# Stacking the last 42 hidden channels' three products into one contraction in a two-layer transformer kernel

## What was changed

The host writes the last 42 rows of `w2` two more times below themselves, into rows that held zeros. In chunk 5 of the loaded weights, partitions 0 to 41, 42 to 83 and 84 to 125 so hold the same rows. A DMA from SBUF to SBUF puts their low part in place of the high part in partitions 42 to 83, once for each layer. For every item, two more such DMAs put a second copy of the high part of the gated channels into partitions 42 to 83 and the low part into partitions 84 to 125. One product over 126 partitions then is the sum of the three, and `feed(c, d, 5)` does two matmuls in place of six. TensorE waits for both copies before it, and one zero fill is gone.

```diff
+            second, third = slice(TAIL, 2 * TAIL), slice(2 * TAIL, 3 * TAIL)
+
+            def tail_weights(layer):
+                sp.wait_ge(w_lo, WEIGHT["w20" if layer == 0 else "w21"])
+                sp.dma_start(w2_hi[second, FC - 1].bitcast(F32), w2_lo[second, FC - 1].bitcast(F32)).then_inc(tail_w, 16)
+
+            def tail_hi(d):
+                sp.wait_ge(dve_hghi, at(d, FC, FC))
+                sp.dma_start(hg_hi[second, FC - 1].bitcast(F32), hg_hi[0:TAIL, FC - 1].bitcast(F32)).then_inc(tail_load, 16)
+
+            def tail_lo(d):
+                sp.wait_ge(pool_hglo, at(d, FC, FC))
+                sp.dma_start(hg_hi[third, FC - 1].bitcast(F32), hg_lo[0:TAIL, FC - 1].bitcast(F32)).then_inc(tail_load, 16)
+
+            tail_weights(0)
             sp.wait_ge(x1_store, 16 * SEQS)
             sp.wait_ge(y_store, 16 * SEQS)
 
             def run_l(g, layer=None):
                 a, b, c, d, par = l_roles(g)
+                if isinstance(d, int) and d == SEQS:
+                    tail_weights(1)
+                if isinstance(d, int) and d == 0:
+                    sp.wait_ge(zero_made, 2)
+                if d is not None:
+                    tail_hi(d)
+                    tail_lo(d)
                 if has_next(a):
                     sp.wait_ge(pe_xt, at(a, 1, 1))
...
                 pe.wait_ge(dve_hghi, at(d, FC, k + 1))
                 pe.wait_ge(pool_hglo, at(d, FC, k + 1))
+                if k == FC - 1:
+                    pe.wait_ge(tail_load, at(d, 32, 32))
+                    if isinstance(d, int) and d % SEQS == 0:
+                        pe.wait_ge(tail_w, 16 * (d // SEQS + 1))
+                    products = ((hg_hi, w2_hi),)
+                else:
+                    products = ((hg_hi, w2_hi), (hg_hi, w2_lo), (hg_lo, w2_hi))
                 for t in range(NT):
                     rows = slice(t * P, t * P + P)
-                    for j, (s, m) in enumerate(((hg_hi, w2_hi), (hg_hi, w2_lo), (hg_lo, w2_hi))):
+                    for j, (s, m) in enumerate(products):
                         mm = pe.matmul(pb[:, 7, t * D:t * D + D], s[:, k, rows], m[:, k],
-                                       start=(k == 0 and j == 0 and t == 0), stop=(k == FC - 1 and j == 2 and t == NT - 1))
+                                       start=(k == 0 and j == 0 and t == 0), stop=(k == FC - 1 and t == NT - 1))
...
-            nc.gpsimd.memset(hg_hi[:, FC - 1].bitcast(F32), 0.0)
-            nc.gpsimd.memset(hg_lo[:, FC - 1].bitcast(F32), 0.0).then_inc(zero_made, 1)
+            nc.gpsimd.memset(hg_hi[:, FC - 1].bitcast(F32), 0.0).then_inc(zero_made, 1)
...
+    w2 = rows_padded(L0_ffn_w2, FC * P)
+    for copy in (1, 2):
+        w2[:, HID + (copy - 1) * TAIL:HID + copy * TAIL] = w2[:, HID - TAIL:HID]
```

More of the change, by code:

```diff
@@ L248, in build @@
         x1_store, y_store = sem("x1_store"), sem("y_store")
+        tail_w, tail_load = sem("tail_w"), sem("tail_load")
         stats_seen, scores_seen = sem("stats_seen"), sem("scores_seen")
@@ L1616 @@
         "w1": w1_p.reshape(LAYERS, D, W1C * P), "b1": b1_p,
-        "w2": rows_padded(L0_ffn_w2, FC * P), "b2": np.asarray(L0_ffn_b2),
+        "w2": w2, "b2": np.asarray(L0_ffn_b2),
         "rope": rope_tables(), "mask": masks(), "ident": identities(),
```

## The computation

```python
def _layer(x, wqkv, qs, ksc, wo, lg, lb, w1, b1, w2, b2):
    ...
    h = shift_token(x)
    mu = h.mean(-1, keepdims=True)
    var = h.var(-1, keepdims=True)
    h = (h - mu) / jnp.sqrt(var + 1e-05) * lg + lb
    h = h @ w1 + b1
    a, g = jnp.split(h, 2, axis=-1)
    h = a * jax.nn.gelu(g, approximate=False)
    x = x + h @ w2 + b2
    return x
```

## The kernel as it stood

| what | before |
|---|---|
| median time | 1540.19 us (1538.37 to 1541.11, 3 runs) |
| the profiled execution: time, span | 1538.19 us, 1536.4 us |
| TensorE busy, share of the span | 1456.6 us, 95% |
| VectorE busy | 1132.7 us, 74% |
| ScalarE busy | 939.0 us, 61% |
| GpSimd busy | 746.6 us, 49% |
| share of TensorE in the chain that ended last | 77% (VectorE 12%) |
| share of line 756 (`feed`) in that chain | 9% |
| mean granted TensorE clock | 0.983 |

### Its profile

How to read it: one execution, slowest core, us unless ns; L and a number is a source line. 1 busy time by engine, 2 the same in 40 slices (tenths; PEclk the granted TensorE clock), 3 DMA queues, 4 the chain that set the end, 5 groups by cost and what they waited for, 6 DMA issues and landing times.

```text
span 1536.4 us, 33772 instructions
## 1 busy us (share of the span) xinstructions
PE 1456.6 (95%) x11936; PEld 1292.5 (84%) x11936; DVE 1132.7 (74%) x3102; ACT 939.0 (61%) x2670; POOL 746.6 (49%) x571
## 2 busy tenths in 40 slices
PE   4999999868999999999999899999999999999997
PEld 3888888746888899988888788888888888888887
DVE  3766666456787788777778778878878787878874
ACT  2766666435666666666666566666666666666662
POOL 1111211145666666565555555555555555555652
PEclk9999999889999999999999999999999999999999
DMA  6211111200000000000000100101000000000000
GB/s 195 102 61 44 51 59 36 90 21 22 22 22 22 22 22 20 20 20 22 26 21 22 53 28 22 29 28 29 29 29 29 27 27 27 27 27 28 28 29 22
DMA packets 37148, 56.05 MB, mean 36 GB/s; under 512 B 5616, under 2 KB 18752, under 8 KB 37056
## 3 DMA queue, kind: packets, MB, share of 16 engines
q1 hardware_dynamic: 37056, 54.85, 11.2%
HBM read 38.06 MB, written 16.78 MB: 36 GB/s over the span
## 4 chain that ended last, share of the span: by engine, by line
PE 77%; DVE 12%; issue 4%; ACT 4%; SPq 1%; DMA 1%; POOL 1%; DVEq 0%; ACTq 0%; POOLq 0%
PE pb L486 33%; PE pb L756 9%; PE pb L708 6%; PE pb L770 6%; PE pb L739 5%; PE pb L723 4%; PE pb L794 4%; PE pb L547 2%; PE pb L535 2%; PE pb L585 2%; PE pb L589 2%; DVE p_t L1353 2%; DVE r_cos L1318 2%; DVE n_sq L1304 1%; DVE p_t L1339 1%
## 5 line engine op out<-in xcount | busy, mean ns | idle before, releaser
L1530 POOL TENSOR_TENSOR n_inv<-n_cl,half_neg 128x16 f32<-128x16 f32 x64 | 211.1, 3298 | 205.7 <-DVE n_cl L1309 202.2
L1026 ACT ACTIVATE p_t<-p_t,s_nm 128x128 f32<-128x128 f32 (+1 forms) x512 | 226.7, 446 | 34.2 <-DVE s_nm L1339 33.6
L486 PE MATMUL pb<-h_hi,w_hi 128*128 128x256 f32 x704 | 208.3, 296 | 6.0 <-DVE h_lo L1300 3.3
L486 PE MATMUL pb<-h_lo,w_hi 128*128 128x256 f32 x704 | 199.3, 283 | 0.0
L486 PE MATMUL pb<-h_hi,w_lo 128*128 128x256 f32 x704 | 199.2, 283 | 0.0
L1535 POOL TENSOR_TENSOR r_cos<-r_cos,r_sin 128x1024 f32<-128x1024 f32 x64 | 154.6, 2415 | 87.8 <-DVE r_sin L1324 87.8
L984 ACT ACTIVATE qk_sq<-pb 128x512 f32<-128x512 f32 x128 | 72.4, 591 | 183.2 <-PE pb L486 183.2
L1339 DVE CUSTOM_DVE_ANT_0 p_t<-pb,mask_t 128x128 f32<-128x128 f32 (+1 forms) x512 | 152.0, 354 | 43.0 <-PE pb L708 27.2
L1017 ACT ACTIVATE pt_t<-pb 128x512 f32<-128x512 f32 x192 | 114.3, 596 | 106.5 <-PE pb L723 105.6
L486 PE MATMUL pb<-wqkv_hi,xt_hi 128*128 128x512 f32 x384 | 166.7, 434 | 5.8 <-DVE r_sin L1324 4.9
L1557 POOL TENSOR_TENSOR hg_lo<-hg,hg_hi 128x256 fp32r<-128x256 f32 x192 | 139.4, 746 | 54.8 <-DVE hg_hi L1370 54.8
(11 more groups left out here) (138 smaller groups left out, 4151.9 us busy)
## 6 DMA issues: line engine op xcount, KB each, us to landing
x_cur<-y_state SPq DMA_DIRECT2D x32, 256.0 KB, 2.6
x_res<-y_state SPq DMA_DIRECT2D x32, 256.0 KB, 2.6
x_in<-x SPq DMA_DIRECT2D x16, 256.0 KB, 2.9
x_state<-x_x SPq DMA_DIRECT2D x16, 256.0 KB, 2.1
y_state<-y_x SPq DMA_DIRECT2D x16, 256.0 KB, 2.1
y_state<-x SPq DMA_DIRECT2D x16, 256.0 KB, 2.1
x_orig<-x_state SPq DMA_DIRECT2D x16, 256.0 KB, 2.8
out<-x SPq DMA_DIRECT2D x16, 256.0 KB, 2.2
```

The lines of the kernel that those rows point to most:

```text
L486: mm = pe.matmul(dst, s, m, start=(n == 0 and k == 0), stop=(n == len(pairs) - 1 and k == 2))
L1026: e = nc.scalar.activation(pu, pu, ACT.Exp, bias=s_nm[:, j, k:k + 1], scale=-1.0, accum_out=s_sum[:, j, k:k + 1])
L1530: nc.gpsimd.tensor_tensor(n_inv[:, t], n_cl[:, t], half_neg[:], ALU.pow).then_inc(pool_inv, 1)
```

## Timing with the edit

About level: a run takes 0.35% less time than it did.

| | median | ratio to the kernel before, 95% interval |
|---|---|---|
| before, 7 runs | 1540.06 us (1538.37 to 1542.16) | |
| changed, 7 runs | 1534.74 us (1532.16 to 1535.73) | 0.9965 (0.9956 to 0.9975) |

The change makes the kernel 5.3 us faster, less than half of the 12 us that were forecast. The profiled execution of the changed kernel took 1534.95 us with a span of 1533.1 us.

What follows compares the result with a forecast made beforehand. The prediction took TensorE to bound the kernel: 15.1 us saved, less 1 us in the second layer and 2.5 us at the end, is 11.6 us, rounded to 12 off 1540.2 us: 1528.2 us, between 1524 and 1534.5 us.

Steps and rivals of the forecast that it cites:

- The price of a matmul: Chunk 5 on TensorE: each matmul costs its start-to-start step, 0.118 us, so four fewer save 0.47 us per item.
- The loss of 0.05 us per item of the second layer: Second layer: VectorE moves up less than TensorE saves, losing about 0.05 us per item, under 1 us over all.
- the 0.42 us of its bracket: VectorE's wait for the end of chunk 5 before the second residual, 0.42 us, goes and VectorE moves up by that.
- from one item to all 32: TensorE's saving of 0.47 us per item in chunk 5 counted over 32 items, 15.1 us.
- The copies are off the path: Copies per item: high parts ready at 1029.35 us, chunk 5 of the next item some 10 us after the copies land.
- a loss of 2.5 us: End of the program: nothing covers the copies, so they delay the last product by about 2.5 us once.
- SyncE's queue waits for nothing new: SyncE's queue in each item: the added copies bring no new wait there.

## Afterwards

### Why the prediction was right in its sign and half wrong in its size

The forecast was 1528.2 us, 12 us faster, within 1524 to 1534.5 us; the changed kernel took 1534.74 us, 5.3 us faster and just outside.

**The main cause.** The four matmuls that the change removes in each item are worth 0.48 us per pass of the loop in the second layer and nothing in the first (12 first-layer passes took 437.67 us before and 437.79 us after). In the first layer a second loop was as long as the one that the change shortens: VectorE finds the maxima of attention unit 4 (the fifth of six), ScalarE makes its exponentials, VectorE takes the reciprocal of their sums. Before, in the pass looked at, these exponentials ended 0.04 us before VectorE, held up by the product over the last 42 channels (chunk 5), came for them. After, VectorE came early and waited 0.39 us for them. With the exponentials done in two instructions in place of four as well, which changes their values, the changed kernel's first-layer passes were 0.53 us shorter (1525.91 us in all). With the same exponentials in the kernel before, they were only 0.08 us shorter (1536.91 us). With chunk 4 of the second feed-forward product moved in the changed kernel from ahead of the last score products to directly ahead of chunk 5, and nothing left out, the first-layer passes were 0.54 us shorter and the kernel took 1525.63 us.

**The price of a matmul was right.** The prediction took the distance from start to start, 0.118 us, and not the 0.28 us that each matmul shows as its length. The second layer's 0.48 us per pass bears it out; by the lengths it would have been 1.13 us. The Trainium skill, "Perfetto Trace Analysis", section "Identifying the Most-Contended Engine", says that the busy share of matmuls is not a good measure of how close TensorE is to its peak, because they are pipelined. This trace agrees that they overlap: 0.28 us long, 0.12 us apart.

**The loss of 0.05 us per item of the second layer did not come.** The prediction let VectorE move up by the 0.42 us of its bracket, less than the 0.47 us that TensorE loses. But a bracket counts from the end of the instruction ahead, and VectorE's instructions overlap as well: from start to start the step to the second residual went from 1.11 us (1008.29 to 1009.40 us) to 0.62 us (1010.05 to 1010.67 us), 0.49 us less, and the passes won the whole 0.48 us.

**The step that failed was from one item to all 32.** The prediction read one item of the second layer, saw that VectorE's 0.42 us of waiting for chunk 5 would go and that it works without a long gap from there, and took this for every item. That item has an instruction that the first layer lacks: VectorE adds the block's input (line 1382, 0.69 us) between the second residual and the reciprocal, and this covers the exponentials. ScalarE's last step of them in this item, before and then after:

```profile
1009.87 0.19 ACT L1026 ACTIVATION_READ_ACCUMULATOR p_t<-p_t,s_nm 128x1 f32 x1
```

```profile
1011.63 0.18 ACT L1058 ACTIVATION_READ_ACCUMULATOR p_t<-p_t,s_nm 128x1 f32 x1
```

It ended 0.68 us ahead of the reciprocal before (1010.06 to 1010.74 us) and 0.20 us ahead of it after (1011.81 to 1012.01 us). Without the added instruction, in the first layer, VectorE runs into the exponentials; no run took it away, the rows show it. The multiplication by 32 should have been one by 16 at most: at 0.47 us that is 7.6 us. What the stretches of the two traces add up to is 6.24 us won in 13 passes of the second layer and 0.39 us in the change of layers, 0.12 us lost in 12 passes of the first layer and 1.19 us at the end: 5.3 us.

**VectorE's wait for chunk 5 was no proof of its gain.** Taking away the releaser that comes last gains only up to the one that comes next. In the first layer the next one, ScalarE, was no more than 0.04 us behind, and a row of ScalarE at the same time shows it.

**TensorE shows as fully busy in the first layer and still was not what set the time.** From 440 to 650 us the profile before has, by stretch (length, TensorE busy, weight loads, VectorE, ScalarE, GpSimd, clock, DMA):

```profile
440.00:650.00 210.00, 210.00 (x1717) 188.57 (x1716) 168.69 (x475) 137.66 (x361) 126.58 (x85) 1.00 0.07 22
```

210.00 of 210.00 us, with no wait listed for TensorE from 440 to 800 us. But a wait shorter than the overlap of two matmuls does not show as idle. TensorE's timeline at the transposes of unit 5 in one first-layer pass, before and then after:

```profile
606.65 0.28 PE L486 MATMUL pb<-h_hi,w_lo 128*128 128x256 f32 x1
606.89 0.66 PE L723 MATMUL pb<-ones_at,p_t 128*128 128x128 f32 x4
```

```profile
605.01 0.28 PE L511 MATMUL pb<-h_hi,w_lo 128*128 128x256 f32 x1
605.13 0.60 PE L748 MATMUL pb<-ones_at,p_t 128*128 128x128 f32 x4
...
608.50 0.28 PE L511 MATMUL pb<-h_hi,w_lo 128*128 128x256 f32 x1
609.01 0.66 PE L748 MATMUL pb<-ones_at,p_t 128*128 128x128 f32 x4 [0.23 <-DVE p_t L1385]
```

An unhindered step from such a matmul to transposes is 0.12 us (605.01 to 605.13). Before, the step to unit 5 was 0.24 us (0.21 to 0.24 us in all passes of the layer but its first two): TensorE already waited about 0.12 us for VectorE, and the profile called it busy. After, it is 0.51 us (0.49 to 0.51 us in all of them). This takes 0.27 us of the 0.47 us that were saved; 0.16 us more go at the step behind the transposes of unit 4 (0.36 us before, 603.47 to 603.83; 0.52 us after, 605.13 to 605.65), where TensorE waits for VectorE's rotation in the same chain. With the exponentials shortened in the changed kernel, this second step is 0.35 us again and the first one 0.15 to 0.23 us past the layer's first two passes.

The same section of "Perfetto Trace Analysis" in the Trainium skill advises to optimize the engine with the highest occupancy first, and to judge TensorE by the busy share of its weight loads or by its FLOPs. TensorE is first here also by its weight loads, 188.57 of 210.00 us (90%), and in the first layer the advice gave nothing: the measurement decides, and there the loop over ScalarE was what counted.

**The copies are off the path except at the end, as forecast, but not as cheap for SyncE.** Without copies the 12 first-layer passes took 437.73 us, with them 437.79 us. There was room: in the kernel before, chunk 5 of the next item started 16.2 us after the last high parts (1029.35 to 1045.55 us). At the end the forecast was a loss of 2.5 us, and the copies cost 2.15 us (60.19 us against 58.04 us without them); TensorE waits 1.87 us there for the last copy (timeline of TensorE in the changed kernel):

```profile
1528.60 0.47 PE L788 MATMUL pb<-w_hi,hg_hi 128*128 128x256 f32 x2 [1.87 <-DMA hg_hi<-hg_lo]
```

Against the kernel before, the end is only 1.19 us longer, since the last products are shorter too. The prediction's sentence that SyncE's queue waits for nothing new was wrong. SyncE's timeline, before and after:

```profile
561.99 0.36 SPq L463 DMA_DIRECT2D y_state<-x  x1
564.34 0.33 SPq L451 DMA_DIRECT2D x_cur<-y_state  x1
```

```profile
563.58 0.36 SPq L488 DMA_DIRECT2D y_state<-x  x1
582.49 0.82 SPq L455 DMA_DIRECT2D hg_hi<-hg_hi  x1
583.77 0.75 SPq L459 DMA_DIRECT2D hg_hi<-hg_lo  x1
584.79 0.35 SPq L476 DMA_DIRECT2D x_cur<-y_state  x1
```

The load of the next item's input was issued 2.35 us after the store before it and now 21.2 us after it, because SyncE waits first for the gate's high parts (done at 582.46 us). By the median of 2.7 us the load lands at about 587.5 us; TensorE turns it at 601.63 us, so it costs nothing here. That was luck of the slack, not foresight.

### What to carry to other kernels

When a cut should move a wait, look in every stage of the kernel, not in one item, at what the waiting engine does next and when the other inputs of that instruction came: a gain stops at the second-latest releaser, which was here no more than 0.04 us behind in the first of the two layers. Two loops of equal length must be shortened together, or work moved from ahead of one to beside it, as with chunk 4 (1534.74 to 1525.63 us). Judge whether a pipelined engine waits by the steps from start to start against an unhindered step; its busy share and its list of waits miss what is shorter than the overlap.

### What was not expected of the hardware

A copy of 42 KB within SBUF is only a little quicker to use than a load six times as large: in the one place where an instruction waited for it, from the start of its issue at 1526.37 us to the matmul at 1528.60 us there are 2.23 us, against a median of 2.7 us from issue to landing for a load of 256 KB. SyncE is busy with the issue of one such copy for 0.75 to 0.82 us, twice the 0.35 us that it takes for the load of 256 KB. Why, no run here shows.
